# First attention of a two-layer decoder: a third PSUM bank for the row maxima, shared with the projections

## The edit

A function walks the list ahead of time and gives each maximum one of three banks: psT, psU, or psP, whichever was used longest ago. psP is open to a maximum only if at least two maxima stand between it and the last step of `keys`, `queries`, `shift` or `end`, and none of these is among the next three steps of the list. Before a maximum TensorE waits until VectorE has taken the one that last used its bank; for psP it waits besides until the last projection and the last turned shift have been read. Before a projection or a turning it waits until VectorE has taken the last maximum in psP.

```diff
--- before.py
+++ after.py
@@ -283,6 +283,31 @@
         order = list(steps())
         done = ordinals(order)
 
+        max_banks = (psT[0], psT[1], psP)
+
+        def banks_of_maxima():
+
+            kinds = [step[0] for step in order]
+            shared = [i for i, kind in enumerate(kinds) if kind in ("keys", "queries", "shift", "end")]
+            places, last, behind, clear = [], [-3, -2, -1], [], 0
+            for i, kind in enumerate(kinds):
+                if kind != "max":
+                    clear = 0 if i in shared else clear
+                    continue
+                free = clear >= 2 and not any(i < u <= i + 3 for u in shared)
+                clear += 1
+                place = min((0, 1, 2) if free else (0, 1), key=lambda b: last[b])
+                behind.append(max(last[place] + 1, 0))
+                last[place] = len(places)
+                places.append(place)
+            return places, behind
+
+        max_place, max_behind = banks_of_maxima()
+
+        def on_shared_bank(groups):
+
+            return max((g + 1 for g in range(groups) if max_place[g] == 2), default=0)
+
         def qk_count(pair, c):
             return done["keys", pair, c] + 2 * done["queries", pair, c]
 
@@ -314,6 +339,8 @@
                         pe.wait_ge(qk_taken, n["keys"] + 2 * n["queries"])
                     if n["shift"]:
                         pe.wait_ge(shift_taken, n["shift"])
+                    if on_shared_bank(n["max"]):
+                        pe.wait_ge(max_taken, on_shared_bank(n["max"]))
                     for k in range(KD):
                         ins = pe.matmul(psP[:, :], w[:, k, :], hAT[:, k, c * BANK:(c + 1) * BANK],
                                         start=(k == 0), stop=(k == KD - 1))
@@ -334,9 +361,14 @@
                 elif kind == "max":
                     pair, c, r, h, j = at
                     w = BANK if j < c else (r + 1) * P
-                    bank = psT[n["max"] % 2]
-                    if n["max"] >= 2:
-                        pe.wait_ge(max_taken, n["max"] - 1)
+                    g = n["max"]
+                    bank = max_banks[max_place[g]]
+                    if max_behind[g]:
+                        pe.wait_ge(max_taken, max_behind[g])
+                    if max_place[g] == 2:
+                        pe.wait_ge(qk_taken, n["keys"] + 2 * n["queries"])
+                        if n["shift"]:
+                            pe.wait_ge(shift_taken, n["shift"])
                     if (r, h, j) == (0, 0, 0):
                         pe.wait_ge(qk_taken, qk_count(pair, c))
                     ins = pe.matmul(bank[:, 0:w], qA[:, c % 2, h, r * P:(r + 1) * P],
@@ -454,7 +488,7 @@
                     dve.wait_ge(max_ready, n["max"] + 1)
                     if (r, h, j) == (0, 0, 0) and n["row_max"]:
                         dve.wait_ge(row_max, n["row_max"])
-                    dve.tensor_reduce(pm[:, h, r, j:j + 1], psT[n["max"] % 2][:, 0:w], AX_X, ALU.max).then_inc(max_taken, 1)
+                    dve.tensor_reduce(pm[:, h, r, j:j + 1], max_banks[max_place[n["max"]]][:, 0:w], AX_X, ALU.max).then_inc(max_taken, 1)
                 elif kind == "row_max":
                     pair, c = at
                     dve.wait_ge(max_taken, n["max"])
```

## What the kernel has to compute

```python
x = L0_attn_x                                   # 1 x 2048 x 256, bfloat16
x = x + _L0_attn_ref(_layernorm(x), ...)        # 16 heads of 16 features
x = x + _L0_ffn_ref(_layernorm(x), ...)         # 8 experts, the best 2
x = x + _L1_attn_ref(_layernorm(x), ...)        # 16 heads, 128 + 64 features, latent
x = x + _L1_ffn_ref(_layernorm(x), ...)         # Hadamard transforms, gate and up

def _L0_attn_ref(x, W_qkv, b_qkv, W_out, b_out):
    q, k, v = jnp.split(x @ W_qkv + b_qkv, 3, axis=-1)        # then 16 heads each
    coef = jnp.einsum('bhqd,bhkd->bhqk', q_h, k_h) / 4
    coef = jnp.where(causal, coef, -jnp.inf)
    att = jnp.einsum('bhqk,bhkd->bhqd', softmax(coef), v_h)
    return att @ W_out + b_out
```

## Baseline

| | before |
|---|---|
| time, median of 3 | 2494.14 us |
| the profiled execution, time and span | 2495.48 us, 2494.2 us |
| TensorE busy | 2217.1 us (89%) |
| VectorE busy | 2148.6 us (86%) |
| ScalarE busy | 1864.8 us (75%) |
| GpSimd busy | 1073.9 us (43%) |
| maxima of psT on VectorE, 320 | 207.3 us busy, 648 ns of one, 55.0 us idle before them |
| maxima of psU on VectorE, 320 | 180.0 us busy, 563 ns of one, 14.0 us idle before them |

### Profiler output for the unedited kernel

One profiled execution on the slowest core, in us unless ns is written; L12 is line 12 of the kernel. 1 busy time (PEld: TensorE's weight loads), 2 busy tenths in 40 slices (PEclk: granted clock), 3 DMA queues, 4 the chain that ended last, 5 costly groups with the idle time before them and its releaser, 6 DMA issues.

```text
span 2494.2 us, 50463 instructions
## 1 busy us (share of the span) xinstructions
PE 2217.1 (89%) x18456; PEld 1580.5 (63%) x18544; DVE 2148.6 (86%) x3182; ACT 1864.8 (75%) x2640; POOL 1073.9 (43%) x1480
## 2 busy tenths in 40 slices
PE   4888888869997899999999999999999999988899
PEld 2444444445554567777777777777767767766587
DVE  6888888858896899999999999999999999988521
ACT  4877777746666588888888888888888888878411
POOL 3312111101213475665665656656656656632200
PEclk9999999989998899999999999999999999999899
DMA  3000000040000399999999999999999999999100
GB/s 127 1 2 1 2 1 1 2 96 20 1 1 1 62 183 191 193 193 191 191 191 194 194 191 191 197 185 195 195 191 190 193 193 189 202 196 198 42 17 17
DMA packets 1119317, 300.67 MB, mean 121 GB/s; under 512 B 1107232, under 2 KB 1116416, under 8 KB 1118208
## 3 DMA queue, kind: packets, MB, share of 16 engines
q1 hardware_dynamic: 1116224, 295.21, 68.2%
q10 hardware_dynamic: 2848, 2.23, 0.3%
HBM read 18.45 MB, written 2.10 MB: 8 GB/s over the span
## 4 chain that ended last, share of the span: by engine, by line
DVE 29%; PE 21%; issue 10%; ACT 5%; DMA 2%; SPq 0%; DVEq 0%; ACTq 0%
DVE lows L1601 13%; DVE parts L1617 13%; PE psS L1552 3%; PE psOb L1472 3%; PE psS L1455 2%; DMA partsT<-parts 2%; PE psS L1456 2%; PE psS L1457 2%; ACT parts L1801 2%; PE psOb L1508 1%; PE psOb L1473 1%; ACT prob L1791 1%; PE psOb L1572 1%; PE psPb L1572 1%; DVE shift L1609 1%
## 5 line engine op out<-in xcount | busy, mean ns | idle before, releaser
L1791 ACT ACTIVATE prob<-psS,shift 128x1024 f32<-128x1024 f32 x512 | 574.3, 1122 | 171.2 <-DVE shift L1609 161.7
L1617 DVE TENSOR_TENSOR parts<-prob,parts 128x1024 f16<-128x1024 f32 x512 | 661.0, 1291 | 23.2 <-ACT parts L1801 20.1
L1601 DVE TENSOR_REDUCE lows<-psS 128x1 f32<-128x1024 f32 x512 | 621.3, 1213 | 4.9 <-PE psS L1457 4.7
L1801 ACT CAST parts<-prob 128x1024 f16<-128x1024 f32 x512 | 536.7, 1048 | 19.7 <-DMA partsT<-parts 15.8
L1455 PE MATMUL psS<-k_hi,q_lo 128*128 128x512 f32 x1024 | 449.7, 439 | 100.0 <-ACT prob L1791 92.8
L1472 PEld LDWEIGHTS psOb<-kv,partsT 128*128 128x128 f16 x4096 | 356.6, 97 | 91.4 <-issue 75.3
L1472 PE MATMUL psOb<-kv,partsT 128*128 128x130 f16 x4096 | 396.7, 221 | 12.7 <-DMA partsT<-parts 12.4
L1456 PE MATMUL psS<-k_lo,q_hi 128*128 128x512 f32 x1024 | 407.3, 398 | 0.0
L1457 PE MATMUL psS<-k_hi,q_hi 128*128 128x512 f32 x1024 | 406.8, 397 | 0.0
L1473 PE MATMUL psOb<-kv,partsT 128*128 128x66 f16 x4096 | 386.5, 192 | 0.0
L1473 PEld LDWEIGHTS psOb<-kv,partsT 128*128 128x128 f16 x4096 | 360.1, 98 | 1.0 <-issue 1.0
(11 more groups left out here) (293 smaller groups left out, 3913.5 us busy)
## 6 DMA issues: line engine op xcount, KB each, us to landing
partsT<-parts SPq DMA_TRANSPOSE x512, 4.8
ef<-in_ewT SPq DMA_DIRECT2D x1, 2048.0 KB, 10.3
rf<-in_rwT SPq DMA_DIRECT2D x1, 2048.0 KB, 10.0
outw_s<-in_outwT SPq DMA_DIRECT2D x1, 2048.0 KB, 8.7
trig<-in_trig SPq DMA_DIRECT2D x2, 1024.0 KB, 11.2
out_x<-ot SPq DMA_DIRECT2D x16, 128.0 KB, 1.7
wug<-in_wupT SPq DMA_DIRECT2D x4, 256.0 KB, 3.9
wug<-in_wgateT SPq DMA_DIRECT2D x4, 256.0 KB, 3.8
```

The source lines that it names most:

```text
L1601: dve.tensor_reduce(lows[:, n % 2, g:g + 1], psS[:, (2 * n + g) % 3, :], AX_X, ALU.min).then_inc(half_min, 1)
L1617: dve.tensor_tensor(parts[:, s, 1, :], prob[:, g, :], parts[:, s, 0, :], ALU.subtract).then_inc(low_done, 1)
L1791: act.activation(prob[:, g, :], psS[:, (2 * n + g) % 3, :], ACT.Exp, bias=shift[:, n % 2:n % 2 + 1], scale=-1.0).then_inc(exp_done, 1)
L1801: act.copy(parts[:, s, 0, :], prob[:, g, :]).then_inc(high_done, 1)
```

## A guess before measuring

No engine is full; TensorE and VectorE hold one another up through two banks. Of 52 us of VectorE's waits, 26 lie where the third bank acts and 10 come back: 2494 - 10 = 2484 us, range 2473 to 2494.

## Timing with the edit

Change in run time: -0.45%.

The changed kernel takes 2482.45 us (median of five runs, 2481.76 to 2486.59) against 2495.09 us before (median of five runs, 2493.24 to 2496.24): a ratio of 0.9955, with a 95% interval of 0.9944 to 0.9966, so 0.45% faster.

The account below looks back on a forecast made before the run.

Parts of the forecast that it names:

- its sum: VectorE's waits for TensorE ahead of maxima: 52 us over 640, 26 where the third bank acts, 10 us coming back.
- TensorE and VectorE hold one another up through two banks: At psT and psU, 60 to 500 us: VectorE idles 43.1 us until TensorE delivers; TensorE idles 8.3 and 21.2 for banks.
- Some 120 of 640 maxima land in the projections' bank: Mostly blocks c = 3, half of c = 2: there TensorE may run one maximum further ahead, about 0.6 us of VectorE's work.
- half lies where the third bank acts: Of VectorE's 52 us of waits ahead of 640 maxima, 26 us lie where the third bank turns with the others.
- two fifths of that half come back, 10 us: Of the 26 us of VectorE's waits where the third bank acts, 10 us were expected back.
- the waits at a pair's end stay: VectorE's waits at a pair's end, like those behind a long run of products, remain; no separate size given.
- The way to the other side: Some 96 projections and turnings held 0.15 us each, plus added waits: 14 us less gain 4, 2504 us; slower chance 0.10.
- The end moves with the stage: The stage is serial with all that follows, so the kernel's end moves by the same 10 us, 2494 to 2484.

## Looking back

### Why the prediction was right, and where its sum was not

The forecast was 2484 us, and 2482.45 were measured. The main cause of the 12.6 us (2495.09 to 2482.45) is that TensorE may run a third maximum ahead of VectorE. With the same three banks and the same added waits, but TensorE held to two maxima ahead, the kernel took 2506.33 us, slower than before the change. The stage is the first attention up to the last shift that TensorE turns. Up to there the change gains 15.27 us (482.72 against 497.99); held to two maxima it loses 5.45 (503.44). So the lead is worth 20.72 us, and what came with the shared bank takes 5.45 of it.

Two terms for what follows: c = 0 to 3 are the four blocks of 512 queries in each of the eight pairs of heads, and "six pairs" is the stretch from the last turned shift of pair 0 to that of pair 6, with 480 of the 640 maxima in either kernel.

- *TensorE and VectorE hold one another up through two banks.* Right. Over six pairs the stage went from 343.66 to 333.79 us while no work was taken away. The Trainium skill's page "Perfetto Trace Analysis", section "Optimization Strategy", reads a gap that keeps coming back on the engine that should be busy as a sign that buffers may be too few; the trace agrees, with TensorE's rest of 1.86 us for a bank in the block c = 2 of each of the seven later pairs.

- *Some 120 of 640 maxima land in the projections' bank, out of most of the blocks c = 3, half of c = 2 and little of c = 0 and 1.* The count was right (129 of 640, and of 16 in a pair 8 in c = 3, 5 in c = 2 and 3 in c = 1). The prediction did not say where the gain lies; by its count more of it would lie in c = 3 than in c = 2, and that is not so: the blocks c = 2 gave 7.16 of the 9.87 us of six pairs, c = 3 only 3.20. With the bank in c = 2 alone these blocks took 18.1 us instead of 19.0, with it in c = 3 alone those took 19.5 instead of 20.1, each for itself.

- *Of VectorE's wait for TensorE, 52 us over the stage, half lies where the third bank acts; two fifths of that half come back, 10 us, and the waits at a pair's end stay.* The total, 10 us forecast and 12.6 measured, was near, but by terms that partly stood for others, and so in part by luck. Over six pairs VectorE's wait for TensorE ahead of maxima fell from 38.3 to 34.0 us, a ninth and not the fifth that was forecast; taken from 480 to all 640 maxima, that is an estimated 5.7 of the 10 us. VectorE's account of the 9.87 us has three parts of nearly one size. Its idle time ahead of maxima fell by 3.4 us (41.3 to 37.9). That ahead of the sums of the products fell by 3.2 (11.2 to 8.0), which the sum did not have: of the two such waits of a pair the first, 1.24 us, stays, and the second, 0.63 us, goes, because TensorE, with a bank more, is no longer stopped in between: VectorE gets from the first sums to the second in 6.86 us instead of 7.76 (8.71 where the clock fell). And its busy time fell by 3.26 (289.92 to 286.66) with the same reductions, whose lengths add up to 291.0 us before and 291.5 after, since those that follow at once overlap a little. The pair's end, which was to keep its waits, is where most was gained.

- *The granted clock*, which the forecast left out. Before, at 1.86 us of rest in the block c = 2, the clock fell in three of seven later pairs (two in a second execution): the 128-column matmul took 0.31 instead of 0.22 us for some 3 us, the stretch's granted clock was 0.91, and the block took 19.95 instead of 19.01 us. With the third bank and its lead in those blocks, and kept away from projections and turnings, no rest of TensorE between the two waits for sums was over 0.53 us in pair 6, and the clock fell in none of 21 blocks of three executions. That is two to three times 0.94 us, or 2 to 3 of the 15.3. The bank alone does not hold the clock: with the three banks and two maxima ahead it fell in three of seven of these blocks, and with the third bank beside projections and turnings too in four. The Trainium skill's page "TensorE: Matmul & The Clock Gate", section "What's actually happening", has the gate follow how busy TensorE has lately been, over a window that runs freely and does not start anew with the kernel; that the same rest let it fall in some pairs and not in others agrees.

- *The way to the other side: projections and turnings held by a maximum in their bank, and the added waits, cost 14 us.* A price exists, but in the change it is smaller and of another kind. With maxima kept away from those steps, each block becomes 0.11 us longer by a wait that is already fulfilled (the lines are in the last section). The kernel with the banks and waits but without the lead lost 3.31 us over six pairs, of which 24 such waits make 2.6, and 5.45 up to the last shift (2.0 of it in the first pair, where the granted clock also differs). With the third bank everywhere the holding is real: a turning that had to wait waited 1.3 us and a projection 0.8, and the kernel took 2549 us, 2.2% more than before.

- *The end moves with the stage.* Nearly. The stage gains 15.3 and 15.1 us in two executions each, the spans 13.1 and 14.0. What follows the stage took 1996.2 and 1997.9 us before, 1998.4 and 1999.0 after, and 1995.7 to 2001.3 in four other variants that differ only inside the stage. So it varies by some us from one execution to another; whether 1 or 2 us of the difference belong to the change stays open.

### What to carry to other kernels

Where two engines pass tiles through two buffers and neither is full, look for the place where the taker stops for something else: in this kernel a third buffer was worth most there, and part of what it saved appeared behind it, in a wait that is booked on another engine. A buffer borrowed from another use paid only away from that use; lent beside it too, the same bank turned a gain of 0.45% into a loss of 2.2%. Count the price of the added waits by a run that has them without the benefit.

### What the runs showed of the hardware that was not expected

A wait that is already fulfilled is not free on TensorE. In nearly every block the keys are projected into psP as soon as VectorE has copied the turned shift out of it. The change puts one more wait between that and the projection, for the last maximum in psP, which VectorE has read before it copies the shift. Here is the step in pair 6, after the shift of c = 0, before the change and then after it.

```profile
...
387.63 0.21 DVE L470 COPY nmT<-psP 128x128 bf16<-128x128 bf16 x1
...
387.99 0.59 PE L318 MATMUL psP<-hAT,wk_p 128*128 128x512 bf16 x2
...
```

```profile
...
378.06 0.21 DVE L504 COPY nmT<-psP 128x128 bf16<-128x128 bf16 x1
...
378.53 0.59 PE L345 MATMUL psP<-hAT,wk_p 128*128 128x512 bf16 x2
...
```

From the copy's start to the projection it is 0.36 us before (0.36 or 0.37 in 29 of 30 blocks) and 0.47 after (0.46 to 0.51 in 27 of 29), 0.11 us more, and the block is 0.11 us longer, also where VectorE reads no maximum from the third bank (c = 0, 6.59 to 6.70 us). The first such projections in the list, ahead of which no maximum has yet been in psP, have no added wait: one of them in the change, two with the bank in c = 2 alone, three with it in c = 3 alone. All six came after 0.36 or 0.37 us, and every later one of these three kernels after 0.46 or more. Whether the wait would cost less if it stood ahead of the one for the shift was not tried.

And a rest of 1.86 us went ahead of each fall of the granted clock to its lower level (1.2 of 2.4 GHz, 0.31 against 0.22 us for 128 columns) in the blocks c = 2 of the kernel before, in two or three of seven pairs with the same instructions and the same rest in the same places.
